# Working out ten PSUM addresses of a stride in one row, ahead of the stride's waits

### What is the reference?

```python
def _scatter_mean_layer(x, src, dst, num_nodes):
    msgs = x[src]
    summed = jax.ops.segment_sum(msgs, dst, num_segments=num_nodes)
    counts = jax.ops.segment_sum(jnp.ones((src.shape[0],), dtype=x.dtype), dst, num_segments=num_nodes)
    return summed / jnp.maximum(counts, 1.0)[:, None]
...
x = x + _L0_gnn_ref(h, edge_index, ...)
x = x + _L1_gnn_ref(h, edge_index)
x = x + _L2_gnn_ref(h, src, dst, ...)
x = x + _L3_gnn_ref(h, edge_index, edge_attr_32, ...)
```

### Which lines change?

The address of each clear and each product of a stride is made, and lowered to register operations, behind the fetch and in front of the stride's first wait. The clears and products then use the addresses made there. Number and order of products, clears and waits stay as they were.

```diff
                     place = fetched[j % AHEAD * STRIDE:(j % AHEAD + 1) * STRIDE]
                     ahead = fetched[AHEAD * STRIDE + j % AHEAD].with_bounds(min_val=0, max_val=(PAIRS - 1) * 1024)
+                    to_clear = [flat[:, 512 * i + 511:][:, bass.ds(ahead, 1)] for i in range(2)]
+                    to = [flat[:, bass.ds(at, cols)] for at in place]
+                    for at in to_clear + to:
+                        e.lower_ap(at)
                     if j >= 2:
                         e.wait_ge(copied.sem, copied.at(j - 1))
-                    for i in range(2):
-                        clear(flat[:, 512 * i + 511:][:, bass.ds(ahead, 1)])
+                    for bank in to_clear:
+                        clear(bank)
                     if j % per == 0:
                         e.wait_ge(hots.sem, hots.at(2 * (j // per) + 2))
                     for i in range(j * STRIDE, min(s.csteps, (j + 1) * STRIDE)):
                         hot = (slice(None), i // keep % ring, i % keep // 2, slice(None), i % 2)
-                        last = e.matmul(flat[:, bass.ds(place[i - j * STRIDE], cols)], lows[hot], keys[hot], start=False, stop=True,
+                        last = e.matmul(to[i - j * STRIDE], lows[hot], keys[hot], start=False, stop=True,
                                         skip_group_check=True)
                     last.then_inc(*counted.up())
```

### What does the profiler show before the change?

The page is one execution under the profiler, slowest core; times in us unless marked ns, Lnnn a source line. Parts: engine busy times, 40 slices in busy tenths (PEclk is TensorE's granted clock), DMA queues, the critical chain, the costliest instruction groups (busy, mean ns, idle before and its releaser), DMA issues. The chain is left out here.

```text
span 2234.5 us, 37102 instructions
## 1 busy us (share of the span) xinstructions
PE 1911.7 (86%) x11265; PEld 1332.3 (60%) x11265; DVE 1236.5 (55%) x2729; ACT 1080.3 (48%) x2477; POOL 871.6 (39%) x884
## 2 busy tenths in 40 slices
PE   4566666899889999967899999999999999898866
PEld 2455555655578887734466666666666666665544
DVE  4766666577744242466545545545555545555575
ACT  0355565677355333431345455545555545546435
POOL 1000000000000000037777777777777777777300
PEclk9555555699999999978999999999999999999877
DMA  2100000000124100033333333333333333333111
GB/s 71 61 1 1 1 1 1 8 0 0 29 75 128 41 1 6 1 88 89 93 94 97 87 95 96 88 99 94 88 98 93 89 94 94 86 100 89 43 34 29
DMA packets 132412, 133.33 MB, mean 60 GB/s; under 512 B 28969, under 2 KB 102274, under 8 KB 132226
## 3 DMA queue, kind: packets, MB, share of 16 engines
q1 hardware_dynamic: 104450, 73.76, 11.4%
q0 software_dynamic: 27776, 57.20, 10.3%
HBM read 126.05 MB, written 4.82 MB: 59 GB/s over the span
## 5 line engine op out<-in xcount | busy, mean ns | idle before, releaser
L2156 POOL DMA_INDIRECT rows<-x_l,src x856 | 848.2, 991 | 278.7 <-issue 253.3
L2353 DVE TENSOR_TENSOR bent<-psum,bent 128x512 f32<-128x512 f32 x214 | 147.7, 690 | 315.3 <-ACT bent L2280 315.0
L2280 ACT ACTIVATE bent<-psum 128x512 f32<-128x512 f32 x214 | 126.4, 591 | 398.5 <-PE psum L2183 376.2
L2240 PEld LDWEIGHTS psum<-both,node_hot 128*128 128x128 f32 x1712 | 233.4, 200 | 108.0 <-issue 102.1
L2183 PE MATMUL psum<-ident,rows 128*128 128x128 f32 x1712 | 245.8, 289 | 40.4 <-DMA rows<-x_l,src 39.0
L2240 PE MATMUL psum<-both,node_hot 128*128 128x144 f32 x1712 | 271.9, 307 | 2.8 <-DVE acc L2444 2.1
L770 ACT ACTIVATE counts<-psum (+1 forms) x181 | 181.3, 1002 | 176.3 <-PE psum L763 112.2
L2183 PEld LDWEIGHTS psum<-ident,rows 128*128 128x128 f32 x1712 | 218.9, 199 | 75.2 <-DMA rows<-x_l,src 66.0
L2307 ACT ACTIVATE apart<-iota,rel 128x128 bf16<-128x128 f32 x828 | 262.3, 388 | 0.1
L2177 PE MATMUL psum<-edges,w_e 32*128 32x512 f32 x428 | 242.1, 645 | 0.0
L1146 POOL TENSOR_TENSOR ht<-ht,mix_rows 128x512 f32<-128x512 f32 (+1 forms) x7 | 7.8, 1149 | 588.1 <-ACT mix_rows L1187 588.1
(11 more groups left out here) (343 smaller groups left out, 2405.9 us busy)
## 6 DMA issues: line engine op xcount, KB each, us to landing
rel_row<-e_rel_rows SPq DMA_DIRECT2D x107, 256.0 KB, 3.5
edges<-edge_t SPq DMA_DIRECT2D x428, 32.0 KB
rows<-x_l,src POOLq DMA_INDIRECT x856
edge_part<-edge_t SPq DMA_DIRECT2D x40, 320.0 KB, 3.1
ht<-x SPq DMA_DIRECT2D x6, 256.0 KB, 2.8
new<-e_new_before SPq DMA_DIRECT2D x12, 128.0 KB
new<-e_new_behind SPq DMA_DIRECT2D x12, 128.0 KB
x_l<-rows SPq DMA_DIRECT2D x4, 320.0 KB
```

Of the source, the lines that this page charges most:

```text
L2156: e.indirect_dma_start(rows[:, g % ring, j * ROW:(j + 1) * ROW], None, k.xl, bass.IndirectOffsetOnAxis(ap=src[:, at:at + 1], axis=0)).then ...
L2240: final = e.matmul(to, near_hot[:, at, j, :], both[:, at, j, :], start=j % 2 == 0, stop=j % 2 == 1)
L2353: e.tensor_tensor(bent[:, g % 3, :], z_banks[g % 3], bent[:, g % 3, :], ALU.max).then_inc(*leaky.up())
```

### How long did it take before?

| | before |
|---|---|
| Median of 3 runs (lowest to highest) | 2239.63 us (2237.43 to 2239.76) |
| Span of the profiled execution, which has no time of its own beside it | 2234.5 us |
| TensorE products, whole span | 1911.7 us, 86% |
| Line 763, the products of the stage | 1431, 202.1 us busy, mean 284 ns |
| Line 770, the read-outs | 181, 181.3 us busy, mean 1002 ns |
| Granted TensorE clock, 77 to 415 us | 0.50 to 0.52 |

### What did the forecast say?

The prediction took TensorE to bound the count stage: 60 fetched strides losing up to 0.25 us each (15 us) and 3 us in the other 119 gave 2239.6 + 18, about 2257 us, between 2222 and 2285.

### Did it help?

Faster: a run takes 4.0% less time than it did.

| | before | after |
|---|---|---|
| Median | 2239.7 us (4 runs, 2237.43 to 2244.92) | 2148.54 us (4 runs, 2145.76 to 2150.78) |
| Ratio, 95% interval | 1 | 0.9599 [0.9583, 0.9615] |
| Profiled execution: time, span | span 2234.5 us | 2145.76 us, span 2144.0 us |
| Instructions | 37102 | 36029 |
| Line of the products: first to last weight load | 78.9 to 415.3 us | 79.0 to 323.2 us |

The kernel became 91 us faster. The whole difference lies in the count stage: its products took 336.4 us from the first weight load to the last, and take 244.2 us now, which is 92 us less. Three strides fell from 5.64 to 4.09 us (each stretch over 179 strides, times three).

What follows compares the result with a forecast made beforehand.

Steps and rivals of the forecast that it cites:

- That TensorE sets the pace of the stage, and that no wait in it ends last: Count stage: VectorE and ScalarE mostly wait for TensorE, so addresses moved ahead of the waits are hidden behind none.
- That a row of ten addresses takes 0.40 us, as 2 x 51 + 8 x 37 ns: TensorE's sequencer, each stride: two clear addresses at 51 ns and eight product addresses at 37 ns make 0.40 us.
- That the pace of the products can give back at most 0.1 us a stride: Eight products of a stride: starts go from 0.12 us apart to 105 ns at best, at most about 0.1 us back.
- The bound of 105 ns for a product: Products of the count stage: one weight load alone takes 105 ns, so products start no closer together than that.
- That nine addresses behind the fetch would lengthen the stop in front of a fetched stride by 0.35 us: Every third stride: nine addresses, about 0.35 us, stand between fetch and first clear; net loss up to 0.25 us, 60 times.
- The way to the other side that the prediction named: Count stage: sequencer runs ahead, row hidden behind queued products, 0.1 us saved each stride, about 2223 us; faster got 0.24.

### Why was the prediction wrong?

The forecast was 2257 us, slower, between 2222 and 2285; measured was 2148.5 us.

*That TensorE sets the pace of the stage, and that no wait in it ends last: right of the kernel before.* ScalarE and VectorE each waited over 110 us for products there, and in all 176 strides from the fourth on the read-out that a stride needs had ended at least 1.37 us before its first address operation. With the change the row does run ahead: in 117 of 176 strides it begins before that read-out has ended. Yet with the row of addresses moved behind the stride's waits the kernel took 2151.2 us, close to the 2148.5 us with the row ahead. So the place against the waits is worth almost nothing while ScalarE sets the pace, as it does in both of these kernels.

*That a row of ten addresses takes 0.40 us, as 2 x 51 + 8 x 37 ns: this is the step that failed, twice.* First, the price of an address was read off its record. In the trace of a kernel whose row was kept at ten single operations, those of 37 ns start 94.5 ns apart though nothing stands between them, so each holds the sequencer for some 57 ns that no record shows. The Trainium skill, Perfetto Trace Analysis, section Sequencer-only Instruction (DRAIN, etc), says that the profile reports only the execution of such an instruction, not its fetch and decode, the wait or the semaphore push; the trace agrees, and for a single address the unseen 57 ns are more than the 37 ns that are seen. Ten single addresses (109 ns from start to start for a clear's, 94.5 for a product's) thus took about 0.97 us of a stride's 1.23 us: TensorE's sequencer was the limit, not its array. Priced at 0.40 us they looked like a cost to be added to a stride; they were most of the stride. Second, ten addresses that stand together do not stay ten operations: they became four, of up to three addresses and 74 ns each, 132 ns from start to start. The row takes 0.51 us (from 206.824 to the first clear's load at 207.331), not 0.97.

**Main cause.** The sequencer of TensorE set the time of the stage, and the change took from it six of ten address operations in each stride and nine of the ten changes between addresses and products. With the row in the same place but kept at ten single operations the kernel took 2206.1 us, 33 us below before. So 33 us came from the one place, and the other 58 us from the smaller number that was then left, up to where ScalarE took over. With addresses in threes between the products, five operations in place of four and four places in place of one, it took 2147.4 us, the whole gain: a single place is not needed for it.

*That the pace of the products can give back at most 0.1 us a stride: mis-sized.* Strides that follow one another came from 1.23 us down to 0.77 and 0.89 us apart (medians). The bound of 105 ns for a product came close: behind the first few of a stride the products start 102 to 106 ns apart now (105 in the mean), at the granted clock of 0.50 that both traces have from 160 to 320 us, the lower of the two levels, 1.2 GHz. The Trainium skill, TensorE: Matmul & The Clock Gate, section Wait — 56ns, not 53.3ns?, gives the number of columns over 1.2 GHz from start to start at that level; for 125 columns an estimate of 104 ns from that page, and the trace agrees within about 1 ns. What the bound missed is that the clears and the first two products do not need 105 ns each: by the starts of their weight loads, from the first clear to the second are 0.11 us, from there to the first product 0.07, and to the next two products 0.03 and 0.06 us. The clears of a stride, left out of the bound, take 0.17 us up to the first product now and took 0.26; the products up to the next clear take 0.72 and took 0.97.

*That nine addresses behind the fetch would lengthen the stop in front of a fetched stride by 0.35 us: wrong in sign.* The row does stand there: from the fetch's end to the first clear's load are 0.57 us, where they were 0.16. But the fetch, 1.87 us in both traces, now starts at 204.89 us, 1.23 us before the last product of the stride ahead of it ends at 206.12; before, it started 0.26 us ahead of that end. The stop fell from 1.96 to 1.48 us: a sequencer that is done early with a stride starts the next fetch early, and the products that are queued cover more of it.

*The way to the other side that the prediction named, a sequencer that runs ahead of TensorE so that the row is hidden, at 2223 us: the right mechanism at under a fifth of its size*, since it went by the same 0.1 us of pace (17 us below before, where 91 were measured).

Why the gain ends at 91 us: ScalarE reads a stride out every 1.36 us, 1.00 us of work and 0.35 us between, in which its own three address operations stand (88, 35 and 43 ns by their records), and 179 x 1.36 = 243 us is the 244 us that the products' line now lasts. When ScalarE too worked its addresses out ahead of its waits, the kernel fell to 2124.7 us, and for the most part TensorE's sequencer was the limit again: in 35 of 57 stretches from one fetch to the next, of some 3.7 us, it had no gap of over 0.15 us.

### What carries over to other kernels?

Where an engine's instructions take addresses from registers, count its sequencer's operations as well as the engine's work, and price them by the distance from one start to the next, never by the record. The sign to look for is the one that the kernel before showed: each product starts a fixed 50 ns behind its own address operation, and the next operation just behind that product, so that nothing is ever queued. Such an engine is fed by a sequencer that can't keep up, though its products overlap and it looks busy. Put register operations next to one another so that they can be packed, and look in the trace at how many are left. Before hoping for more, look at which engine comes next: here three strides went from 5.64 to 4.09 us, and at 4.08 us ScalarE took over.

### What did the runs show of the hardware?

- An address operation on TensorE's sequencer costs about 57 ns beside its record (94.5 ns between starts for 37 ns, 132 ns for 74 ns); three addresses in one operation cost 132 ns, three single ones 284 ns.
- Pushing products is cheap for the sequencer: between the last operation of one row and the first of the next, with ten loads and ten products between, lay 0.10 us (207.281 to 207.384), of which some 57 ns are the operation's own.
- The record of a weight load grew from 105 to 145 ns (medians) when loads followed one another without a gap, though they start 106 ns apart: it isn't a bound on the pace.
- A fetch of 28 words from SBUF into TensorE's registers took 1.87 us in both traces (median of 60), and it is still the longest thing that its sequencer does in this stage: of 4.09 us for three strides it fills nearly half.
